# Leaving out the identity matmuls that fill TensorE's waits in an eight-core hybrid layer

### What does this kernel compute?

```python
# attn_a
lin = lambda mix, W: (x + xx * mix) @ W.T          # xx = previous row - x; six of them: r w k v a g
u = alpha * k * v
state = state * d_t + u_t                          # scan over the 1024 rows
mn = groupnorm(r * state) * gn_w + gn_b
return mn * g @ W_out.T + b_out
# attn_b
Q, K, V = x @ Wq.T + bq, x @ Wk.T + bk, x @ Wv.T + bv
Q, K = _apply_rope(Q, K)
attn = jax.nn.softmax(einsum('bhqd,bhkd->bhqk', Q, K) / sqrt(8), axis=-1)
return einsum('bhqk,bhkd->bhqd', attn, V) @ Wo.T + bo
# ffn: 8 experts, top 2, and a shared one
h = silu(einsum('tkd,hd->tkh', xs, w1[e]) + b1[e])
x2 = einsum('tkh,dh->tkd', h, w2[e]) + b2[e]
x3 = einsum('tkd,hd->tkh', xs, w3[e]) + b3[e]
y = y + sum(x2 * x3 * mask, axis=1)
z = silu(xt @ sw1.T) * (xt @ sw2.T) @ sw3.T
# the layer
x = x + attn_a(ln(x)); x = x + ffn(ln(x)); x = x + attn_b(ln(x)); x = x + ffn(ln(x))
```

### What was edited?

The helper that issues the identity matmuls, its table of counts and all its calls are gone. Nothing else differs: the other instructions, their order on each engine and their waits stay as they were.

```diff
-        def keep_warm(pe, bank, n):
-
-            for _ in range(n):
-                nc.tensor.matmul(bank[:, 0:D], IDENT, IDENT, start=True, stop=True)
...
             gate_rows(pe, first)
-            keep_warm(pe, BANK[7], WARM["inputs_2" if first else "inputs_0"])
             gate_rows(pe, first + 1)
...
-        WARM = {"x": 7, "mix": 4, "norm_2": 8, "route_0": 9, "gates_0": 4, "inputs_0": 4, "parts_3": 5, "norm_5": 22, "parts_5": 8,
-                "rows_first": 43, "sums": 2, "heads": 3, "turned": 3, "norm_6": 17, "parts_6": 4, "route_2": 12, "gates_2": 3, "inputs_2": 3, "hidden_2": 2}
...
             pe.wait_ge(S["ld_c"], 16)
-            keep_warm(pe, BANK[4], WARM["x"])
             turn(pe, 0, TURN_BANK[0])
-            keep_warm(pe, BANK[4], WARM["mix"])
...
             pe.wait_ge(S["gates"], 5 * NC)
-            keep_warm(pe, BANK[4], WARM["norm_2"])
             turn(pe, 2, TURN_BANK[2])
             pe.wait_ge(S["ld_f"], 2 * 16)
-            keep_warm(pe, BANK[4], 3)
             f_logits(pe, 0)
             a_spread(pe, 1)
-            keep_warm(pe, BANK[4], 3)
             a_out(pe, 1)
...
-            keep_warm(pe, BANK[7], WARM["route_0"])
             f_gate_turn(pe, 0)
-            keep_warm(pe, BANK[7], WARM["gates_0"])
...
                     turn(pe, 3, TURN_BANK[3])
-                    keep_warm(pe, BANK[7], WARM["parts_3"])
...
-            keep_warm(pe, BANK[6], WARM["norm_5"])
             pe.wait_ge(S["fx"], NC)
             turn(pe, 5, TURN_BANK[5])
-            keep_warm(pe, BANK[6], WARM["parts_5"])
...
             b_values(pe, 1)
-            keep_warm(pe, BANK[0], WARM["rows_first"])
...
                 max_unit(pe, u)
-                if 2 <= u < AHEAD - 1:
-                    keep_warm(pe, BANK[0], 2)
...
-            keep_warm(pe, BANK[7], WARM["sums"])
             sums_turn(pe, NG - 1)
-            keep_warm(pe, BANK[7], WARM["heads"])
...
-            keep_warm(pe, BANK[7], WARM["turned"])
...
-            keep_warm(pe, BANK[4], WARM["norm_6"])
             turn(pe, 6, TURN_BANK[6])
-            keep_warm(pe, BANK[7], WARM["parts_6"])
             f_logits(pe, 2)
             f_shared_up(pe, 2, 0)
             f_shared_up(pe, 2, 1)
-            keep_warm(pe, BANK[7], WARM["route_2"])
             f_gate_turn(pe, 2)
-            keep_warm(pe, BANK[7], WARM["gates_2"])

             def down_beside(n):
-                if n == NC * E - 1:
-                    keep_warm(pe, BANK[7], WARM["hidden_2"])
```

### Where does the old version spend its time?

How to read it: one execution, slowest core, us unless ns; L and a number is a source line. 1 busy time by engine, 2 the same in 40 slices (tenths; PEclk the granted TensorE clock), 3 DMA queues, 4 the chain that set the end, 5 groups by cost and what they waited for, 6 DMA issues and landing times.

```text
span 270.9 us, 4527 instructions; the slowest of 8 cores (266.0 to 270.9 us)
## 1 busy us (share of the span) xinstructions
PE 226.1 (83%) x1623; PEld 153.1 (57%) x1632; DVE 183.2 (68%) x393; ACT 123.9 (46%) x247; POOL 77.2 (29%) x72
## 2 busy tenths in 40 slices
PE   0669877692999779999896994969999999999993
PEld 0657656582774346654475993724444444489872
DVE  3977598789767956569788921946676672065784
ACT  1627617330446354453561150036667677723561
POOL 0584342966005543146653160000000000000032
PEclk9999999777799979999999799779999999999998
DMA  6991000000000000000000585852000000000000
GB/s 151 278 273 47 4 0 0 1 2 5 0 1 0 0 2 1 0 0 2 0 2 0 112 213 135 192 177 47 3 3 3 0 3 4 0 2 1 2 0 19
DMA packets 10883, 11.43 MB, mean 42 GB/s; under 512 B 957, under 2 KB 9069, under 8 KB 10861
## 3 DMA queue, kind: packets, MB, share of 16 engines
q1 hardware_dynamic: 9806, 10.68, 15.1%
q10 hardware_dynamic: 1056, 0.47, 0.7%
HBM read 8.06 MB, written 3.08 MB: 41 GB/s over the span
## 4 chain that ended last, share of the span: by engine, by line
PE 55%; DVE 27%; issue 7%; DMA 5%; SPq 4%; POOL 1%; ACT 1%; DVEq 0%; ACTq 0%
PE BK L1033 7%; PE BK L1014 6%; PE BKP L317 6%; PE BKP L321 4%; PE BKP L977 4%; PE BKP L323 3%; PE BKP L322 3%; SPq L928 3%; DVE BMV L256 2%; PE BKP L680 2%; DVE MR L986 2%; PE BK L597 2%; PE BK L680 2%; DMA q_parts<-PRTQ 2%; DVE XN L268 2%
## 5 line engine op out<-in xcount | busy, mean ns | idle before, releaser
L986 DVE TENSOR_REDUCE MR<-BKP 128x1 f32<-128x1024 f32 x32 | 38.7, 1224 | 26.3 <-PE BKP L977 26.3
L714 POOL TENSOR_TENSOR Y<-Y,PRD 128x512 f32<-128x512 f32 (+1 forms) x17 | 19.3, 1137 | 112.5 <-DVE PRD L700 112.2
L317 PE MATMUL BKP<-CONST 128*128 128x128 f32 x252 | 36.5, 302 | 9.5 <-DMA CONST<-in_const 9.5
L317 PEld LDWEIGHTS BKP<-CONST 128*128 128x128 f32 x252 | 34.1, 214 | 10.5 <-DMA CONST<-in_const 9.5
L1014 PE MATMUL BK<-QH,SCR 128*128 128x256 bf16 x128 | 25.1, 280 | 2.5 <-DMA QH<-NGM 2.5
L625 ACT ACTIVATE WSPLIT<-XM 128x512 fp32r<-128x512 f32 (+1 forms) x24 | 13.4, 559 | 28.1 <-DVE XM L618 18.2
L1022 ACT ACTIVATE X3S<-BK 128x512 f32<-128x512 f32 x32 | 19.0, 596 | 11.7 <-PE BK L1014 10.9
L977 PE MATMUL BKP<-SCR,QH 128*128 128x512 bf16 x55 | 18.2, 404 | 5.0 <-DMA QH<-q_parts 2.8
L1022 ACT ACTIVATE PRD<-BK 128x512 f32<-128x512 f32 x32 | 19.1, 598 | 5.7 <-PE BK L1014 4.7
L321 PE MATMUL BKP<-WSPLIT,WEH 128*128 128x512 f32 (+1 forms) x36 | 19.2, 533 | 0.0
L633 POOL TENSOR_TENSOR WSPLIT<-XM,WSPLIT 128x512 fp32r<-128x512 f32 x8 | 10.4, 1295 | 30.7 <-ACT WSPLIT L625 30.7
(11 more groups left out here) (263 smaller groups left out, 505.4 us busy)
## 6 DMA issues: line engine op xcount, KB each, us to landing
k_parts<-PRT SPq DMA_DIRECT2D x4, 288.0 KB, 4.2
k_parts<-PRT SPq DMA_DIRECT2D x2, 576.0 KB, 7.6
SCR<-k_parts SPq DMA_DIRECT2D x4, 288.0 KB
SCR<-k_parts SPq DMA_DIRECT2D x2, 576.0 KB
X<-in_x SPq DMA_DIRECT2D x2, 256.0 KB, 5.7
COS<-in_cos SPq DMA_DIRECT2D x1, 512.0 KB, 6.1
SIN<-in_sin SPq DMA_DIRECT2D x1, 512.0 KB, 5.9
WA<-in_w_a ACTq DMA_DIRECT2D x1, 448.0 KB, 7.4
```

The costliest lines, as they stand in the source:

```text
L317: nc.tensor.matmul(bank[:, 0:D], IDENT, IDENT, start=True, stop=True)
L714: nc.gpsimd.tensor_tensor(Y[:, j % 2, 0:w], Y[:, j % 2, 0:w], PRD[:, e % 2, 0:w], ALU.add).then_inc(S["y"], 1)
L986: nc.vector.tensor_reduce(MR[:, r % 2, u % UNITS:u % UNITS + 1], MXB[u % 2][:, :, :], AX.XY, ALU.max).then_inc(S["mr"], 1)
```

### What were the times without the change?

| | |
|---|---|
| median of 3 runs | 274.24 us (273.41 to 283.25) |
| span of the profiled execution, slowest core (core 6) | 270.9 us |
| spans of the 8 cores | 266.0 to 270.9 us |
| mean granted TensorE clock, by core | 0.945 to 0.968 |
| PE busy | 226.1 us (83%) x1623 |
| DVE busy | 183.2 us (68%) x393 |
| ACT busy | 123.9 us (46%) x247 |
| POOL busy | 77.2 us (29%) x72 |
| identity matmuls (L317), PE busy | 36.5 us x252 into BKP, 13.8 us x106 into BK |
| chain that ended last | PE 55%, DVE 27%, issue 7%, DMA 5%, SPq 4% |

### Did it help?

Slower: a run takes 2.4% more time than it did.

The changed kernel takes 281.49 us (median of 4 runs, 281.37 to 282.4) against 275.57 us before; the ratio is 1.0239, with a 95% interval of 1.0184 to 1.0294. It is slower by about 6.5 us, clear of noise, though the interval leaves open whether that is over 2%; the forecast was 278.6 us. One run of the kernel before, 283.25 us, fell in a slower state of the chip that comes whatever the kernel, and the ratio leaves it out.

What follows compares the result with a forecast made beforehand. TensorE was taken to wait mostly for VectorE, ScalarE and loads, the identity matmuls setting its clock. 274.2 - 4.5 + 9.8 gave 279.5 us, lowered to 278.6 for cold stretches hidden behind VectorE; range 273 to 285.

Steps and rivals of the forecast that it cites:

- Most of the 50 us is off the path, and what the matmuls set is the clock: Whole kernel: the identity matmuls stand in TensorE's waits, so most of their 50 us costs nothing; they keep the clock granted.
- The first projections: At 16 us the projections, at full clock before, would start cold: +2 us.
- The first expert loop: Identity matmuls ahead of the loop shrink to the ScalarE and VectorE steps behind them, -2.5 us; longer cold start, +1.8 us.
- Keys and queries near 150 us: Products of keys and queries near 150 us run cold, +1.5 us; identity matmuls removed near 149 us save about 1 us.
- The attention's start: The start of the attention, already half at half clock, would lose +1 us.
- The tail: Cold work: transpose, logits and gates about +1.2 us, shared product +0.9, first experts +1.4; removed identity matmuls save 1 us.
- The sum: Whole kernel: 274.2 us less 4.5 saved plus 9.8 given back by half clock, 279.5 us.
- a deduction of about 1 us: Some cold stretches would hide behind VectorE, so the forecast was lowered from 279.5 to 278.6 us.
- The other side: Long loops keep full clock; the chain's 15 us of identity records give back half with few cold starts: near 270 us.

### Why was the prediction right, and which of its terms were mis-sized?

The main cause: without the identity matmuls TensorE's granted clock falls to half (1.2 GHz) in the waits and stays there while TensorE is what the kernel waits for. Putting them back in three places (ahead of the first projections, in the first mixture, behind the attention) took the kernel from 1.0239 of the time before to 1.0039, and the average core from 277.0 us to 270.3 (269.6 before). Keeping all 179 but with 2 columns each left the mean clock at 0.827: their presence does not hold the clock. That kernel took 297.18 us, since its identity matmuls, slow at half clock, outlasted the waits they stood in.

- **"Most of the 50 us is off the path, and what the matmuls set is the clock": right.** TensorE's busy time fell by 24 us and the kernel became 6.5 us slower. The mean granted clock went from 0.957 to 0.841.
- **The first projections, forecast +2 us: 1.6 us in the median core.** For the first 7 to 12 of them, by core, 512-column matmuls start 0.43 us apart, 0.23 before. The full clock before had been read from the profile's record, which shows 1.00 there in both kernels; the distance of 0.23 us is what shows it. With the matmuls put back there alone the average core gained 1.4 us, but the time of the kernel did not move (1.0247 against 1.0239): in the profiled execution its two slowest cores had full clock in the projections and lost their time later.
- **The first expert loop, forecast -2.5 us saved ahead of it and +1.8 for a colder start, together -0.7: it came to +2.2, and a second cold stretch is what the sum lacked.** The saving was there (2.2 us), and the colder start cost 1.6 us: the loop ran at half clock up to 77 to 80 us, where it had been back at full at 69 to 75. But near 100 us, where neither kernel has an identity matmul, all eight cores now fell to half for about 7 us, where before three of the eight did, for about 3. That part of the loop took 20.4 us instead of 17.3. Together the loop lost 4.4 us. With the first mixture's matmuls back alone it took 59.7 us as before (59.8) against 64.2.
- **Between first projections and gate transpose, forecast nothing: +1.2 us.** The sum had no term for it and gave no reason. The half-clock time near 50 us grew from 3 to 7 us to 14 to 17. With the first mixture's matmuls back, some of which stand here, the stretch took 39.2 us, against 40.1 in the changed kernel and 39.0 before.
- **Keys and queries near 150 us, forecast +1.5 - 1 us: 0.** The median core is 5.0 us behind at the transpose of the keys' second chunk and again 5.0 at the attention's first matmul (166.7 to 171.7 us). **The attention's start, forecast +1 us:** +1.3 us up to the attention's end. Leaving out only the middle's 83 matmuls cost 0.4%, about 1.1 us.
- **The tail, forecast +3.5 us for cold work and 1 us saved, together +2.5: +2.7 us.** The shared product went from 0.89 to 1.71 us, the logits from 0.47 to 1.03. With the tail's matmuls back alone it took 28.9 us, as before, against 31.6. The 1 us saved did not come: from the residual add to the gate transpose the changed kernel takes 10.6 us against 10.1, so the cost was 2.7 us against the 3.5, and nothing came off it.
- **The sum** was 4.4 us after a deduction of about 1 us for cold stretches that would hide behind VectorE; 6.5 us came. The deduction had no row behind it, and it pulled the wrong way. The direction and the mechanism were forecast; the size came low by a third, for want of the stretch near 100 us above all.
- **The other side**, 15 us of identity records on the chain giving back half: they gave back 2.2 us at one place. In the tail, steps of ScalarE and VectorE filled all of it (10.6 us where there had been 10.1).

The Trainium skill, "TensorE: Matmul & The Clock Gate", Part 1, says that "the default state is throttled, and activity releases the throttle". The traces agree: in the changed kernel the first matmuls at 16 us run at half speed after a start with almost no work. It also says there that the number of cold matmuls at a start varies from run to run. Here it varied between cores of one execution: twelve at half speed on core 1, between seven and eight on core 2, between eight and nine on core 6.

What is open: why a half-clock stretch near 100 us grows when matmuls some 30 us earlier are gone. With the first mixture's matmuls back it shrank to about 3 us on four cores and none on the other four. But two cores of other runs had no such stretch without them, so that their absence alone does not fix it; no run separates the earlier clock from the time at which each piece of the colder loop falls.

### What carries over to other kernels?

A filler matmul on the chain of waits is not a cost until the next releaser is shown to come earlier; price it against the half-clock time of the TensorE-bound stretch behind it, here 2 us against 4.5. Fill the waits that stand ahead of TensorE-bound work and leave out those ahead of transfers: 96 of the 179 matmuls brought back all but 0.4%. In a program on eight cores judge such a change by the spans of all cores too: 1.4 us gained on the average core did not show in a time that is set by the slowest of eight.

### What did the runs show of the hardware that was not expected?

- A full row of TensorE beside a half clock: with 2 columns per matmul PE was busy 4.00 of 4.00 us in each stretch from 256 to 276 us, at a granted clock of 0.50. An f32 identity record of 2 columns took 0.20 us there (24 in 4.91 us), nearly as long as one of 128 columns at half clock (0.226 us, 8 in 1.81 us) and more than one of 128 columns at full clock (0.112 us, 24 in 2.68 us).
- The record of the granted clock can be wrong at the start: the changed kernel shows 1.00 for 16 to 20 us, while its 512-column matmuls start 0.43 us apart, as at half clock. Until the first change in the record, the distance of like matmuls is the better witness.
- Half-clock time is not spread evenly over the cores of one execution. Before, the stretch near 100 us fell to half on three cores of eight, and another one near 179 us, at the attention's start, on three as well (1, 3 and 6). Those three had spans of 270.0 to 270.9 us; of the other five four had 266.0 to 268.0 and one 270.1.
